# Turning two pieces of a chunk together in row halves, and refilling the slot by row halves

### Which function is being tuned?

```python
def _L0_gnn_ref(states, adj, W_msg, b_msg, W_ih, W_hh, b_ih, b_hh):   # states = x
    agg = adj @ states
    msg = jax.nn.relu(agg @ W_msg.T + b_msg)
    return _gru_cell(msg, states, W_ih, W_hh, b_ih, b_hh)

def _gru_cell(x, h, W_ih, W_hh, b_ih, b_hh):
    i_r, i_z, i_n = jnp.split(x @ W_ih.T + b_ih, 3, axis=-1)
    h_r, h_z, h_n = jnp.split(h @ W_hh.T + b_hh, 3, axis=-1)
    r = jax.nn.sigmoid(i_r + h_r)
    z = jax.nn.sigmoid(i_z + h_z)
    n = jnp.tanh(i_n + r * h_n)
    return (1.0 - z) * n + z * h

out = _layernorm(x + _L0_gnn_ref(x, adj, ...), axis=-1)
```

### What does the change do?

The first and second piece of a chunk are turned as before. The third and fourth are now turned by two transposes that each take half of the rows (8 of the 16 row groups) of both pieces; the first of the two waits until the ring has room for the fourth piece, and both pieces count as turned only after the second. The row groups of the first half of a slot are loaded again once the first of these transposes is done, the other half after the second, so that a chunk is loaded with 8 issues in place of 4. POOL's blocks of the four pieces are 2, 2, 3, 3 where they were 3, 2, 3, 2, and DVE's are 1, 1, 0, 1 where they were 0, 1, 0, 2. One copy at the very end of ScalarE's program goes with this.

```diff
@@ -50,7 +50,10 @@
     RING = 4
     HALVES = 2
     CHUNK_INC = 16 * QUADS
+    ROW_GROUPS = GROUPS // HALVES
+    FIRST_PAIR = PIECES_CHUNK - 2
     HALF = COLS // 2
+    WIDTH = ROWS // HALVES
     WARM_UP = 10
     EPS = 1e-5
     LAG = 2
@@ -65,7 +68,7 @@
 
     def chunk_count(t, q):
 
-        return CHUNK_INC * (CHUNKS // RAW * t + q // RAW + (1 if q % RAW else 0))
+        return HALVES * CHUNK_INC * (CHUNKS // RAW * t + q // RAW + (1 if q % RAW else 0))
 
     def x_blocks(q):
         return slice(q * BLOCKS // QUARTERS, (q + 1) * BLOCKS // QUARTERS)
@@ -81,7 +84,7 @@
         return PER if s % PER == PER - 1 else SPLIT
 
     def pool_blocks(s):
-        return (SPLIT, SPLIT - 1, SPLIT, 2)[s % PER]
+        return (2, 2, SPLIT, SPLIT)[s % PER]
 
     def vector_blocks(s):
         return range(pool_blocks(s), split_blocks(s))
@@ -165,6 +168,7 @@
         half_in = [sem(f"half_in{k}") for k in range(HALVES)]
         warmed = sem("warmed")
         piece_turned = sem("piece_turned")
+        rows_turned = sem("rows_turned")
         high_done = sem("high_done")
         low_done = sem("low_done")
         high_copied = sem("high_copied")
@@ -232,16 +236,19 @@
                 sp.wait_ge(x_low_done_ve, QUARTERS)
                 sp.wait_ge(x_low_done_pool, QUARTERS)
 
-            def load_chunk(t, q):
-                slot = q % RAW
+            def load_part(t, q, k):
+
+                slot, groups = q % RAW, slice(k * ROW_GROUPS, (k + 1) * ROW_GROUPS)
                 for h in SP_BANDS:
-                    sp.dma_start(raw[LANES * h:LANES * (h + 1), slot, :, :],
-                                 adj_v[h, t, :, :, q * COLS:(q + 1) * COLS]).then_inc(raw_in[slot], 16)
+                    sp.dma_start(raw[LANES * h:LANES * (h + 1), slot, groups, :],
+                                 adj_v[h, t, :, groups, q * COLS:(q + 1) * COLS]).then_inc(raw_in[slot], 16)
 
             def next_chunk(t, q):
 
+                sp.wait_ge(rows_turned, CHUNKS * t + q - RAW + 1)
+                load_part(t, q, 0)
                 sp.wait_ge(piece_turned, PIECES * t + PIECES_CHUNK * (q - RAW + 1))
-                load_chunk(t, q)
+                load_part(t, q, 1)
 
             def load_rows(t):
 
@@ -267,7 +274,8 @@
             load_half(0)
             load_half(1)
             await_split()
-            load_chunk(0, 1)
+            load_part(0, 1, 0)
+            load_part(0, 1, 1)
             load_rows(0)
             for q in range(RAW, CHUNKS):
                 next_chunk(0, q)
@@ -314,17 +322,31 @@
                         ve.wait_ge(half_in[k // (PIECES_CHUNK // HALVES)], CHUNK_INC)
                 elif k == 0:
                     ve.wait_ge(raw_in[q % RAW], chunk_count(t, q))
-                if first and s == RING - 1:
+                if first and s == RING - 2:
                     ve.wait_ge(warmed, 1)
-                if not first or s >= RING:
-
-                    ve.wait_ge(high_used, PIECES * t + s - RING + 1)
-                    ve.wait_ge(low_done, PIECES * t + s - RING + 1)
-                    if vector_blocks(s - RING):
-                        ve.wait_ge(ve_low_done, VE_TILE * t + ve_lows(s - RING + 1))
-                src = raw[:, q % RAW, :, k * PER * LANES:(k + 1) * PER * LANES]
-                dst = turned[:, s % RING, :, :].rearrange("p b (g c) -> p g b c", c=LANES)
-                nc.vector.transpose(dst, src).then_inc(piece_turned, 1)
+                if k <= FIRST_PAIR:
+
+                    free = s + 1 if k == FIRST_PAIR else s
+                    if not first or free >= RING:
+
+                        ve.wait_ge(high_used, PIECES * t + free - RING + 1)
+                        ve.wait_ge(low_done, PIECES * t + free - RING + 1)
+                        if vector_blocks(free - RING) or free != s and vector_blocks(s - RING):
+                            ve.wait_ge(ve_low_done, VE_TILE * t + ve_lows(free - RING + 1))
+                if k < FIRST_PAIR:
+                    src = raw[:, q % RAW, :, k * PER * LANES:(k + 1) * PER * LANES]
+                    dst = turned[:, s % RING, :, :].rearrange("p b (g c) -> p g b c", c=LANES)
+                    nc.vector.transpose(dst, src).then_inc(piece_turned, 1)
+                    return
+
+                half = k - FIRST_PAIR
+                src = raw[:, q % RAW, half * ROW_GROUPS:(half + 1) * ROW_GROUPS, FIRST_PAIR * PER * LANES:]
+                pair = turned[:, FIRST_PAIR:, :, half * WIDTH:(half + 1) * WIDTH]
+                dst = pair.rearrange("p s b (g c) -> p g (s b) c", c=LANES)
+                if half == 0:
+                    nc.vector.transpose(dst, src).then_inc(rows_turned, 1)
+                else:
+                    nc.vector.transpose(dst, src).then_inc(piece_turned, 2)
 
             def subtract_low(t, s, b, first):
 
@@ -447,21 +469,26 @@
                 act.wait_ge(x_low_done_ve, QUARTERS)
                 act.wait_ge(x_low_done_pool, QUARTERS)
 
-            def load_chunk(t, q):
-                slot = q % RAW
+            def load_part(t, q, k):
+
+                slot, groups = q % RAW, slice(k * ROW_GROUPS, (k + 1) * ROW_GROUPS)
                 for h in ACT_BANDS:
-                    act.dma_start(raw[LANES * h:LANES * (h + 1), slot, :, :],
-                                  adj_v[h, t, :, :, q * COLS:(q + 1) * COLS]).then_inc(raw_in[slot], 16)
+                    act.dma_start(raw[LANES * h:LANES * (h + 1), slot, groups, :],
+                                  adj_v[h, t, :, groups, q * COLS:(q + 1) * COLS]).then_inc(raw_in[slot], 16)
 
             def next_chunk(t, s, last):
 
                 q, k = divmod(s, PIECES_CHUNK)
-                if k == PIECES_CHUNK - 1:
+                if k < FIRST_PAIR:
+                    return
+                if k == FIRST_PAIR:
+                    act.wait_ge(rows_turned, CHUNKS * t + q + 1)
+                else:
                     act.wait_ge(piece_turned, PIECES * t + s + 1)
-                    if q + RAW < CHUNKS:
-                        load_chunk(t, q + RAW)
-                    elif not last:
-                        load_chunk(t + 1, q + RAW - CHUNKS)
+                if q + RAW < CHUNKS:
+                    load_part(t, q + RAW, k - FIRST_PAIR)
+                elif not last:
+                    load_part(t + 1, q + RAW - CHUNKS, k - FIRST_PAIR)
 
             def round_high(t, s, first):
 
@@ -581,7 +609,6 @@
                 copy_highs(TILES - 1, s, False)
                 gru(TILES - 2, s, 0)
                 early(TILES - 1, s)
-            copy_high(TILES - 1, PIECES - 1, PER - 1, False)
             for s in range(PIECES):
                 gru(TILES - 1, s, 1)
```

### What does the profiler show before the change?

The page is one execution under the profiler, slowest core; times in us unless marked ns, Lnnn a source line. Parts: engine busy times, 40 slices in busy tenths (PEclk is TensorE's granted clock), DMA queues, the critical chain, the costliest instruction groups (busy, mean ns, idle before and its releaser), DMA issues.

```text
span 905.7 us, 12305 instructions
## 1 busy us (share of the span) xinstructions
PE 860.7 (95%) x3356; PEld 622.6 (69%) x3356; DVE 783.9 (87%) x728; ACT 616.0 (68%) x645; POOL 785.5 (87%) x330
## 2 busy tenths in 40 slices
PE   4789999999999999999999999999999999999994
PEld 2456777766777777777777777677777767777762
DVE  3597898989989898998989898898989789898782
ACT  1366767776777767777677776767777677777672
POOL 3579899888999999899999989899998989999881
PEclk9899999999999999999999999999999999999997
DMA  9999999999999999999999999999999999999910
GB/s 259 348 339 342 303 320 344 302 329 313 328 335 339 342 298 327 349 301 337 342 340 317 341 334 295 336 330 343 311 340 335 274 339 326 345 305 338 333 38 24
DMA packets 151740, 281.67 MB, mean 311 GB/s; under 512 B 5031, under 2 KB 18734, under 8 KB 151726
## 3 DMA queue, kind: packets, MB, share of 16 engines
q1 hardware_dynamic: 78454, 144.98, 49.8%
q10 hardware_dynamic: 73272, 136.52, 45.5%
HBM read 277.29 MB, written 4.19 MB: 311 GB/s over the span
## 4 chain that ended last, share of the span: by engine, by line
PE 72%; DVE 9%; POOL 9%; issue 4%; DMA 3%; ACTq 1%; ACT 1%; DVEq 0%; POOLq 0%
PE ps_odd L683 9%; PE ps_odd L671 9%; PE ps_odd L672 9%; POOL low L602 8%; PE ps_even L683 8%; PE ps_even L671 8%; PE ps_even L672 7%; PE ps_odd L666 7%; PE ps_even L666 7%; DVE turned L327 6%; DMA raw<-in_adj 2%; DVE low L335 2%; PE ps_m L723 1%; DMA raw<-in_x 1%; PE ps_n L692 1%
## 5 line engine op out<-in xcount | busy, mean ns | idle before, releaser
L602 POOL TENSOR_TENSOR low<-turned,high 128x1536 fp32r<-128x1536 f32 (+1 forms) x256 | 754.2, 2964 | 87.0 <-PE ps_odd L683 33.5
L327 DVE STREAM_TRANSPOSE turned<-raw 128x2048 f32<-128x2048 f32 x256 | 581.7, 2292 | 86.5 <-DMA raw<-in_adj 72.3
L475 ACT ACTIVATE high<-turned 128x1536 fp32r<-128x1536 f32 (+1 forms) x256 | 408.6, 1596 | 204.3 <-POOL low L602 134.1
L671 PE MATMUL ps_even<-high,x_low 128*128 128x512 f32 x384 | 194.7, 507 | 1.0 <-ACT high L475 1.0
L671 PE MATMUL ps_odd<-high,x_low 128*128 128x512 f32 x384 | 193.4, 504 | 0.5 <-ACT high L475 0.5
L672 PE MATMUL ps_even<-high,x_high 128*128 128x512 f32 x384 | 152.4, 397 | 0.0
L672 PE MATMUL ps_odd<-high,x_high 128*128 128x512 f32 x384 | 151.0, 393 | 0.0
L485 ACT ACTIVATE ps_high<-high 128x512 f32<-128x512 f32 x192 | 115.2, 600 | 48.8 <-DVE low L335 45.1
L335 DVE TENSOR_TENSOR low<-turned,ps_high 128x512 fp32r<-128x512 f32 x192 | 124.7, 650 | 2.8 <-PE ps_odd L683 1.9
L683 PE MATMUL ps_odd<-low,x_high 128*128 128x512 f32 x384 | 109.1, 392 | 0.2 <-POOL low L602 0.2
L683 PE MATMUL ps_even<-low,x_high 128*128 128x512 f32 x384 | 109.2, 392 | 0.0
(11 more groups left out here) (93 smaller groups left out, 592.4 us busy)
## 6 DMA issues: line engine op xcount, KB each, us to landing
raw<-in_adj SPq DMA_DIRECT2D x126, 1024.0 KB, 12.3
raw<-in_adj ACTq DMA_DIRECT2D x126, 1024.0 KB, 13.5
rows<-in_x SPq DMA_DIRECT2D x16, 256.0 KB, 9.6
out<-work SPq DMA_DIRECT2D x15, 256.0 KB, 9.5
raw<-in_x SPq DMA_DIRECT2D x8, 256.0 KB, 9.2
raw<-in_x ACTq DMA_DIRECT2D x8, 256.0 KB, 9.9
raw<-in_adj ACTq DMA_DIRECT2D x4, 512.0 KB, 13.8
raw<-in_adj SPq DMA_DIRECT2D x4, 512.0 KB, 13.1
```

The costliest lines, as they stand in the source:

```text
L327: nc.vector.transpose(dst, src).then_inc(piece_turned, 1)
L475: nc.scalar.activation(highs[s % HALVES][:, 0:n * ROWS], turned[:, s % RING, 0:n, :].rearrange("p b r -> p (b r)"), ACT.Copy).then_inc(hig ...
L602: nc.gpsimd.tensor_tensor(lows_of[s % HALVES][:, 0:n], turned[:, s % RING, :, :].rearrange("p b r -> p (b r)")[:, 0:n], highs[s % HALVES][ ...
L671: nc.tensor.matmul(ps[:, :], x_block(x_low, x_low_last, s, b), rhs, start=False, stop=False)
```

### How fast was the old version?

| what | value |
|---|---|
| median of 3 runs | 901.14 us |
| profiled execution, its own time | 907.65 us |
| its span | 905.7 us |
| PE busy | 860.7 us (95%), 3356 matmuls |
| DVE busy | 783.9 us (87%) |
| POOL busy | 785.5 us (87%) |
| ACT busy | 616.0 us (68%) |
| DMA, mean over the span | 311 GB/s |
| loads of `adj`, issue to landing | 12.3 us on SyncE's queue, 13.5 us on ScalarE's |

### Did it help?

Slower: a run takes 9.1% more time than it did.

The changed kernel takes 986.25 us (median of 4 runs, 984.81 to 988.66) against 902.47 us before (4 runs). The ratio on record is 1.0907, with a 95% interval of 1.0871 to 1.0943 (the two medians alone give 1.0928): slower by 9%. The profiled execution spans 986.9 us against 905.7.

What follows compares the result with a forecast made beforehand. The prediction took TensorE to bound the kernel before and a loop through POOL, DVE and ScalarE to bound it after. 901 + 87 for the tiles - 3 at the start = 985 us, range 948 to 1015.

Steps and rivals of the forecast that it cites:

- TensorE bounds the kernel before: Steady stretch before the change: TensorE sets the time, busy 742.85 of 750 us.
- earlier loads win little: Steady stretch: loading earlier can win only the 7 us in which TensorE was idle, and a few more in the first tile.
- A loop of 13.76 us and 0.3 us for handoffs: Each chunk, from POOL's last low to the next chunk's first row half: with estimated handoffs 14.05 us.
- DVE's gate steps placed behind the first row half: Between the row halves: two steps of 0.68 us and statistics of over 1 us lengthen the loop some 2.7 us a tile.
- a tile was forecast at 58.9 us: Each tile with gate work: 4 x 14.05 + 2.7 = 58.9 us in place of 53.1, 5.8 us more.
- 87 were forecast: All 15 tiles with gate work together: 87 us more than before, at 5.8 us a tile.
- A gain of 2 to 5 us at the start: Start of the kernel: loads begin one transpose earlier, which saves 2 to 5 us, entered in the sum as 3.

### Why was the prediction right, and where it was off?

The prediction said 985 us, by a loop that the change closes; 986.25 us were measured, against 902.47 before. The main cause is that loop. The third and fourth piece of a chunk are turned together, by two transposes of half the rows each (the row halves), into a ring of 4 places, so the first of the two may not start before POOL has made the last low of the previous chunk, and the third piece is ready only when the second has ended. In the trace after, one chunk without gate work on DVE takes 13.77 us from first row half to first row half: 2.31 transpose, 0.65 subtraction, 2.29 transpose, 1.49 rounding, and about 7.0 for POOL's lows of the third and fourth piece. The kernel before needed 13.3 us a chunk, gate work included, which TensorE set. That TensorE was no longer the bound can be seen from the 2673 matmuls in 750 us after, 2943 before.

Four runs bear this out. With the pair undone, the new blocks and the halved loads kept but all of a slot's loads issued after the fourth piece, the kernel took 917.12 us. With the early refill alone taken out it took 983.32, so the early refill is not what the first of these runs gave back. With ScalarE's later issues moved behind the fourth rounding it took 987.77. With POOL's blocks at 3, 2, 2, 3 in place of 2, 2, 3, 3, which takes 1.1 us of POOL's work and one subtraction of DVE's out of the loop and keeps the transposes and the loads, it took 933.19. So the pair costs what the work behind it makes of it: 9% with 3 and 3 blocks of POOL for the third and fourth piece, 3% with 2 and 3. The pair with the blocks of the kernel before (3, 2, 3, 2) was not run.

Point by point:

- *TensorE bounds the kernel before, and the ring hides from it DVE's wait for loads of 57.0 us, so earlier loads win little*: it held as far as shown. With the early refill and without it the changed kernel is equally fast within the intervals (ratios 1.0907 and 1.0869); in the kernel before, the early refill was not run alone.
- *A loop of 13.76 us and 0.3 us for handoffs*: the mechanism held, the handoffs were mis-sized. The trace shows 13.77 us in all. A DVE instruction starts up to 0.08 us before the recorded end of the one ahead of it (401.28 + 2.31 is 403.59, the next starts at 403.51), and these overlaps pay for the handoffs to ScalarE, to POOL and back to DVE of 0.03 to 0.09 us. The Trainium skill, page "Perfetto Trace Analysis", section "Optimizing Scalar/DVE Operations", says that part of an instruction's profiled length is write acknowledgement that overlaps with the next. The trace agrees in that the next DVE instruction starts 0.08 us before the recorded end; what that part of the length is, it does not show.
- *DVE's gate steps placed behind the first row half add some 2.7 us a tile*: it held nearly; the intervals show 0.60, 0.60 and 1.27 us, together 2.47.
- So a tile was forecast at 58.9 us. In the steady stretch it is 57.55 us, over all 15 tiles with gate work 58.2: from the first to the last transposed row block of x the trace has 873.7 us (73.5 to 947.2), before 797.4 (71.2 to 868.6). That is 76 us more where 87 were forecast. By the 57.55 us of the steady stretch the term would be some 20 us too large; what the next point but one names gave back some 10 of these.
- *A gain of 2 to 5 us at the start, as loads begin one transpose earlier*: this step failed. The first tile reaches the same mark 2.3 us later than before, 73.5 us against 71.2, and the end after the last mark takes 39.7 us, 37.1 before. The first tile has the pair's loop too: its first row halves are 13.78 us apart, and the third chunk's first transposes start at 72.42 us, 70.31 before, though their wait for loads is shorter (2.10 us, 2.56 before). Together with the tiles, 76 + 2.3 + 2.6 make the 81 us between the two spans. The number of the forecast is closer than its terms, and that is luck: the tiles were put 11 us too high, start and end together 8 us too low.
- What the forecast did not see is why the tiles took 58.2 us on average and not 57.55. In the first four, DVE waits for loads for up to 4.94 us, and the longest chunk takes 15.95 to 16.43 us where it later takes 15.04. Later TensorE's clock costs some 0.9 us in every second tile (see the last section).

Where the runs were to test the size of the loop, the gains came out short, as the loop had been counted along one path only. With POOL's blocks at 3, 2, 2, 3 a time of 900 to 912 us had been expected and 933.19 was measured: the path from the third piece's rounding over ScalarE (copy, two issues, rounding of 4 blocks) had been ready 0.7 us before POOL needed it in the changed kernel, and was ready 0.83 us after that now. Moving ScalarE's two issues out of this path brought 925.83 us, where 905 to 918 had been expected, while the same move did nothing where POOL was the link. With POOL's blocks at 3, 1, 3, 3, which takes only DVE's subtraction out from between the row halves, 952 us had been expected and 966.12 was measured; there POOL waited in two chunks of four for buffers that TensorE still held, in one of them as TensorE waited 1.73 us for the block that DVE now made later.

### What carries over to other kernels?

When two pieces of a ring are written by shared instructions, the ring is shorter by one place for the first, and the first is late by one instruction. Before such a change, add up the circle: from "place free" over every engine back to "place free", all parallel branches of it, with whatever else those engines have queued in between; compare that with what the bounding engine needs for the same work. Here 13.77 us plus gate work stood against 13.3, and earlier loads could not pay, as no step of the loop waited for them in the steady stretch. The Trainium skill, "Perfetto Trace Analysis", section "Optimization Strategy", says that a gap which repeats on the engine that should be saturated can mean too little room for the next tile, as in the count of buffers. The trace agrees: TensorE, which bounded the kernel before, stands idle about 1.6 us in each tile in the changed kernel, and the place in the ring is what the first row half waits for POOL to free in 44 of 51 chunks.

### What did the runs show of the hardware?

In the changed kernel TensorE's clock falls to its lower level for a few microseconds in seven places between 200 and 850 us, from 262 us on in every second tile. Busy times after in steps of 2 us (PE, PEld, DVE, ACT, POOL; granted clock, DMA share, GB/s), and TensorE's timeline there and one tile on:

```profile
374.00:376.00 2.00, 2.00 (x10) 1.50 (x8) 1.97 (x11) 1.12 (x2) 2.00 (x1) 1.00 1.06 322
376.00:378.00 2.00, 0.40 (x3) 0.02 (x1) 2.00 (x2) 0.04 (x1) 1.67 (x5) 1.00 1.07 252
378.00:380.00 2.00, 1.61 (x3) 0.78 (x4) 1.10 (x2) 2.00 (x2) 0.48 (x1) 0.85 1.07 226
380.00:382.00 2.00, 2.00 (x6) 1.52 (x5) 1.20 (x1) 1.97 (x3) 2.00 (x1) 0.50 1.04 293
382.00:384.00 2.00, 2.00 (x8) 1.58 (x8) 2.00 (x2) 2.00 (x5) 1.49 (x2) 0.79 1.05 346
```

```profile
377.98 1.12 PE L693 MATMUL ps_odd<-turned,x_whole 128*128 128x512 f32 x2 [1.60 <-DVE turned L349]
...
380.52 0.63 PE L698 MATMUL ps_odd<-high,x_low 128*128 128x512 f32 x1
...
384.14 0.40 PE L699 MATMUL ps_odd<-high,x_high 128*128 128x512 f32 x1
...
436.43 1.12 PE L693 MATMUL ps_even<-turned,x_whole 128*128 128x512 f32 x2 [1.61 <-DVE turned L349]
```

Behind the statistics of the layer norm, where the loop is longest, TensorE stands idle 1.60 us, and soon after the granted clock is 0.50, which is 1.2 of 2.4 GHz; a matmul is recorded with 0.63 us in place of 0.40. A few microseconds later it is back at 1.00. One tile on, after an idle time of 1.61 us at 436.43, the clock stays at 1.00. Where it falls, the chunk takes 15.56 us and not 15.04, as POOL then waits 0.51 us for TensorE's low products, and the next chunk takes 14.17 and not 13.77: some 0.9 us in every second tile, though TensorE does not bound the kernel.

In the kernel before, TensorE stood idle for over 1 us only three times between 100 and 850 us, the longest here:

```profile
728.92 0.50 PE L683 MATMUL ps_even<-low,x_high_last 128*128 128x512 f32 x1 [1.55 <-DVE low L335]
```

Its granted clock over this stretch was 1.00; in the changed kernel it was 0.98. With POOL's blocks at 3, 1, 3, 3 TensorE stood idle for 1.72 to 1.75 us once in every tile, and the clock was 1.00 all the same. So the length of one idle time does not tell whether the clock falls: 1.60 us was followed by the fall, 1.61 us one tile on and 1.75 us in the other kernel were not. What decides it, these runs do not show.
